# Row tiles for the scores of two attention layers, in a chain of four layers on one core

**Profile.** One profiled execution on the slowest core, in us unless ns is written; L12 is line 12 of the kernel. 1 busy time (PEld: TensorE's weight loads), 2 busy tenths in 40 slices (PEclk: granted clock), 3 DMA queues, 4 the chain that ended last, 5 costly groups with the idle time before them and its releaser, 6 DMA issues. The chain is left out here.

```text
span 4644.9 us, 95069 instructions
## 1 busy us (share of the span) xinstructions
PE 3798.5 (82%) x26947; PEld 3095.3 (67%) x26956; DVE 3261.4 (70%) x8181; ACT 2750.8 (59%) x7032; POOL 1494.4 (32%) x1616
## 2 busy tenths in 40 slices
PE   5999999989998956649999999999999969770039
PEld 4777777777777742337777777777777759670039
DVE  5887888888888857866666666666666546568777
ACT  4666666666666625536666666666666635359743
POOL 3555555555555530003333333333333300000000
PEclk9999999999999977879999999999999989895569
DMA  2111111111111111240010000000010026210433
GB/s 68 37 38 32 34 41 37 34 33 45 33 34 34 35 35 59 75 140 13 26 32 23 23 23 30 28 23 23 23 35 23 14 88 200 65 34 0 149 109 111
DMA packets 193329, 225.44 MB, mean 49 GB/s; under 512 B 20736, under 2 KB 183296, under 8 KB 193024
## 3 DMA queue, kind: packets, MB, share of 16 engines
q1 hardware_dynamic: 188416, 197.41, 13.8%
q10 hardware_dynamic: 4608, 25.17, 1.7%
HBM read 130.23 MB, written 75.50 MB: 44 GB/s over the span
## 5 line engine op out<-in xcount | busy, mean ns | idle before, releaser
L747 POOL TENSOR_TENSOR a_probs<-a_exps,a_inv_sums 128x512 f32<-128x512 f32 x1024 | 1078.1, 1053 | 1547.4 <-DVE a_inv_sums L716 1544.6
L333 ACT COPY a_pT<-a_ps_pT 128x512 f32<-128x512 f32 x1024 | 593.9, 580 | 602.2 <-PE a_ps_pT L485 545.9
L578 ACT ACTIVATE a_exps<-a_scores_masked,a_minus_max 128x256 f32<-128x256 f32 x1024 | 514.3, 505 | 468.5 <-DVE a_minus_max L706 467.5
L485 PE MATMUL a_ps_pT<-c_ident,a_probs 128*128 128x128 f32 x4096 | 621.3, 274 | 22.7 <-POOL a_probs L747 22.4
L485 PEld LDWEIGHTS a_ps_pT<-c_ident,a_probs 128*128 128x128 f32 x4096 | 499.0, 140 | 196.0 <-POOL a_probs L747 69.1
L709 DVE TENSOR_REDUCE a_minus_max<-a_ps_scores 128x2 f32<-128x512 f32 x512 | 353.6, 691 | 359.8 <-PE a_ps_scores L73 315.2
L578 ACT ACTIVATE a_exps<-a_ps_scores,a_minus_max 128x256 f32<-128x256 f32 x1024 | 481.7, 481 | 95.7 <-DVE a_minus_max L709 90.3
L700 DVE CUSTOM_DVE_ANT_0 a_scores_masked<-a_ps_scores,a_mask 128x256 f32<-128x256 f32 x1024 | 394.3, 420 | 170.6 <-PE a_ps_scores L73 97.3
L502 PE MATMUL a_ps_z<-a_pT,a_v 128*32 128x256 f32 (+1 forms) x4096 | 414.6, 388 | 46.0 <-DVE a_zT_lo L722 23.8
L71 PE MATMUL a_ps_scores<-a_k_blocks,a_qT_lo 128*128 128x512 f32 x1024 | 419.1, 409 | 10.2 <-DVEq L705 6.8
L72 PE MATMUL a_ps_scores<-a_k_blocks,a_qT_hi 128*128 128x512 f32 x1024 | 405.7, 396 | 0.0
(11 more groups left out here) (283 smaller groups left out, 11403.2 us busy)
## 6 DMA issues: line engine op xcount, KB each, us to landing
up_dram<-f1u_staged ACTq DMA_DIRECT2D x32, 768.0 KB, 3.9
f1b_up<-up_dram SPq DMA_DIRECT2D x32, 768.0 KB, 4.2
a_ctx<-in_ctx SPq DMA_DIRECT2D x64, 256.0 KB, 2.9
a_k_blocks<-a_kT SPq DMA_DIRECT2D x512, 32.0 KB, 2.0
x<-a_x_new SPq DMA_DIRECT2D x64, 256.0 KB, 2.2
xn<-a_xn_new SPq DMA_DIRECT2D x64, 256.0 KB, 2.2
a_x<-in_x SPq DMA_DIRECT2D x32, 256.0 KB, 2.9
a_x_res<-in_x SPq DMA_DIRECT2D x32, 256.0 KB, 2.8
```

The costliest lines, as they stand in the source:

```text
L333: copy(pT[:, z % ZB, :, j:j + 2, qt * P:(qt + 1) * P], ps_pT[r % 2][:, :, :, :]).then_inc(pT_done, 1)
L485: last = nc.tensor.transpose(ps_pT[r % 2][:, kt, h, :], probs[:, r % PB, h, kt * P:(kt + 1) * P], ident[:])
L578: nc.scalar.activation(exps[:, s % EB, h, :], src[:, h, :], ACT.Exp, bias=minus_max[:, s % SB, h:h + 1], scale=1.0, accum_out=sums[:, s % ...
L747: nc.gpsimd.tensor_tensor(probs[:, r % PB], exps[:, r % EB], inv_sums[:, r % SB, :].unsqueeze(2).broadcast_to([P, 2, S]), ALU.mult).then_i ...
```

**Timings so far.**

| | before |
|---|---|
| time, median of 3 (lowest, highest) | 4647.9 us (4644.9, 4648.55) |
| the profiled execution's own time; span of its profile | 4644.9 us; 4644.9 us |
| TensorE matmul busy (PE) | 3798.5 us, 82% |
| weight loads busy (PEld) | 3095.3 us, 67% |
| VectorE busy (DVE) | 3261.4 us, 70% |
| ScalarE busy (ACT) | 2750.8 us, 59% |
| GpSimd busy (POOL) | 1494.4 us, 32% |

**Computes.**

```python
# attention 0; q = layernorm(x), k = v = ctx_1024
score = jnp.einsum('bhqd,bhkd->bhqk', qh, kh) / scale + mask
z = jnp.einsum('bhqk,bhkd->bhqd', jax.nn.softmax(score, axis=-1), vh)
x = layernorm(z.transpose(0, 2, 1, 3).reshape(B, S, D) @ Wd, g1, be1) + q
return layernorm(jax.nn.relu(x @ W1 + b1) @ W2 + b2 + x, g2, be2)
# attention 1: the same projections, scores (no mask), softmax and z, then
return out @ Wo
# around each: x = x + tanh(gate) * layer(layernorm(x))
```

**Change tried.** The function becomes two, `masked_attention` (attention 0) and `wide_attention` (attention 1). A step now makes one head's scores for all 256 queries; TensorE issues two heads at each even step, as matmuls of 256 columns that contract over 32 rows (attention 0: two heads' width) or 64 rows (attention 1: one head), alternately on two sets of rows. Scores have four PSUM banks, transposes one, granules two. In attention 1 the keys are stored without zeros. In attention 0 each half of a 32-row tile is zeroed by the scale `own_half` at eviction (ScalarE high, VectorE low, in place of DMAs from `kT`), V, z and Wo lose their zero columns and rows, Wq is negated so that a fused minimum gives minus the maximum, b1 is added by a matmul, and H is evicted straight into its halves. The output projection comes in one part (attention 0; before: two) or two (attention 1; before: four).

```diff
 # both layers
-        SC = 2;  MB = 3      # banks of scores, of granules; ps_pT: 2
+    SC = 4                   # granules: 2; ps_pT: 1
-                            matmul_split(nc, ps_scores[s % SC][:, :, :],
-                                         [((qT[0][:, qb, q_tile, c], qT[1][:, qb, q_tile, c]),
-                                           [k_blocks[:, half, q_tile, h0:h0 + 2, :] for half in range(2)])]
-                                         ).then_inc(scores_full, 1)
+                def pair_scores(b, s):       # attention 1; called where s % 2 == 0
...
+                    pe.wait_ge(scores_free, b.at()(STEPS, s - SC + 2))
+                    passes = [(1, 0), (0, 1), (0, 0)]
+                    for qt in range(TT):
+                        for n, (q_half, k_half) in enumerate(passes):
+                            for j in range(2):
+                                rows = slice(j * DH, (j + 1) * DH)
+                                ins = nc.tensor.matmul(ps_scores[(s + j) % SC][:, qt, :],
+                                                       qT[q_half][rows, pair, qt * P:(qt + 1) * P], kT[k_half][rows, pair, :],
+                                                       start=n == 0, stop=n == len(passes) - 1)
+                                if qt == TT - 1 and n == len(passes) - 1:
+                                    ins.then_inc(scores_full, 1)
-                            pe.wait_ge(pT_done, b.at()(STEPS, s - 3 - 1))
+                            pe.wait_ge(pT_done, b.at()(STEPS, s - 3))
 # attention 0: the matmul of pair_scores, its wait, and the order of granules
+                    pe.wait_ge(max_done, b.at()(2 * STEPS, 2 * (s - SC + 2)))
+                                rows_j = slice((row + j) * RT, (row + j + 1) * RT)       # RT = 32
+                                ins = nc.tensor.matmul(ps_scores[(s + j) % SC][:, qt, :],
+                                                       qT[q_half][rows_j, b.par(), tile, qt * P:(qt + 1) * P],
+                                                       k_blocks[k_half][rows_j, b.par(), tile, half, :],
+    granules = [(0, "H2", -2, 1), (1, "H3", -2, 0), (2, "CT", 1, 1), (3, "Y", -2, 0), (4, "K", 1, 1), (5, "Y", -2, 0),
+                (6, "O", -1, 1), (8, "V", 1, 0), (11, "X5", -1, 1), (11, "XT", 1, 0), (13, "Q", 1, 0), (14, "H0", -1, 1),
+                (15, "H1", -1, 0)]
 # attention 0, VectorE
-                                nc.vector.tensor_scalar(minus_max[:, r, :], row_max[:, r, :], -1.0, None,
-                                                        ALU.mult).then_inc(minus_max_done, 1)
+                                    out=scores_masked[:, s % MB, qt, :], in0=ps_scores[s % SC][:, qt, :], in1=minus_mask[:, qt, :],
+                                    scale=1.0, scalar=-LOWEST, op0=ALU.add, op1=ALU.min,
+                                    accum_out=minus_max[:, s % SB, qt:qt + 1]).then_inc(max_done, 1)
-                        nc.vector.tensor_copy(hT[0][:, 2 * g:2 * g + 2, :], hid[:, g % 2]).then_inc(hi[m], 1)
+                        nc.vector.scalar_tensor_tensor(hT[1][:, tiles, :], whole(m), 0.0, raw(hT[0][:, tiles, :]), ALU.max,
+                                                       ALU.subtract).then_inc(done[m], 1)
 # attention 0, TensorE: O over 2 tiles of z (before: 4), V 256 wide (before: 512), b1
+                        nc.tensor.matmul(out[:, j * S:(j + 1) * S], b1_rows[:, c], ones[:, :], start=True, stop=False)
 # attention 1, K and Q: one eviction of 128 partitions each (before, K: two of 64, into k_blocks)
+                    nc.scalar.copy(destination(m, 0), whole(m)).then_inc(hi[m], 1)
```

More of the change, by code:

```diff
@@ L145, in run_bodies, with masked_attention @@
         body(Body(0, n, n, count))
-def attention_layer(nc, prefix, x_in, ctx_in, x_out, xn_out, w, gate, absmax, ident, eps_tile, minus_half, dh, ffn):
-    HPT = P // dh
-    QT = H // HPT
[L158 to L185, removed]
+def masked_attention(nc, prefix, x_in, ctx_in, x_out, xn_out, w, gate, absmax, ident, eps_tile, minus_half):
+    DH = 16
+    RT = 32
+    HPT = P // DH
+    ROWS = P // RT
+    QT = H // HPT
+    STEPS = H
+    ZT = H // HPT
+    EB, PB, SB, MB, ZB = 2, 4, 4, 4, 2
+    SC = 4
+    granules = [(0, "H2", -2, 1), (1, "H3", -2, 0), (2, "CT", 1, 1), (3, "Y", -2, 0), (4, "K", 1, 1), (5, "Y", -2, 0),
+                (6, "O", -1, 1), (8, "V", 1, 0), (11, "X5", -1, 1), (11, "XT", 1, 0), (13, "Q", 1, 0), (14, "H0", -1, 1),
+                (15, "H1", -1, 0)]
+    LN_X, LN_O, LN_Y, LN_OUT, ADD_XN, ADD_B2 = (4, 10), (7, 8), (6, 9), (14, 15), 9, 13
     parts = {}
@@ L197, in attention_layer @@
         split = lambda name, shape: (t.sb(name + "_hi", shape, F32R), t.sb(name + "_lo", shape, F32R))
[L198 to L207, removed]
+        wq, wk, wv, wo = (split(name, [P, DT, D]) for name in ("wq", "wk", "wv", "wo"))
+        w1, w2 = split("w1", [P, DT, FF]), split("w2", [P, FT, D])
+        minus_mask = t.sb("minus_mask", [P, TT, S])
+        b1_rows, ones = t.sb("b1_rows", [P, FF], F32R), t.sb("ones", [P, S], F32R)
+        rows = {n: t.sb(n, [P, D]) for n in ("b2", "g1", "be1", "g2", "be2")}
+        own_half = t.sb("own_half", [P, 2])
+        v = t.sb("v", [P, 2, TT, H // 2, 4, DH])
         with ExitStack() as inner:
             ti = Tiles(nc, inner, prefix + "w")
[L212 to L215, removed]
+            names = ["Wq", "Wk", "Wv", "Wo", "W1", "W2"]
+            dst = {"Wq": wq, "Wk": wk, "Wv": wv, "Wo": wo, "W1": w1, "W2": w2}
+            stage = {n: ti.sb("stage_" + n, [P, FT, D] if n == "W2" else [P, DT, FF] if n == "W1" else [P, DT, D]) for n in names}
+            stage_b1, b1_lo = ti.sb("stage_b1", [P, FF]), ti.sb("b1_lo", [P, FF], F32R)
             loaded = {n: ti.sem("loaded_" + n) for n in names}
-            rows_loaded, zeroed, hi_ready, scaled = (ti.sem(x) for x in ("rows_loaded", "zeroed", "hi_ready", "scaled"))
+            (rows_loaded, mask_loaded, b1_loaded, b1_zeroed, b1_hi_ready, b1_lo_ready, b1_lo_placed, hi_ready, scaled) = (
+                ti.sem(x) for x in ("rows_loaded", "mask_loaded", "b1_loaded", "b1_zeroed", "b1_hi_ready", "b1_lo_ready",
+                                    "b1_lo_placed", "hi_ready", "scaled"))
             with nc.Block() as block:
@@ L221, in _ @@
                 def _(sp):
-                    for n in ("Wq", "Wk", "Wv"):
+                    for n in names:
                         sp.dma_start(stage[n][:], w[n].rearrange("(k p) n -> p k n", p=P)).then_inc(loaded[n], 16)
[L224 to L239, removed]
@@ new lines, in _ @@
+                    sp.dma_start(stage_b1[0:1, :], w["b1"].unsqueeze(0)).then_inc(b1_loaded, 16)
+                    sp.dma_start(minus_mask[:], w["mask"].rearrange("a b (t p) k -> p (a b t) k", p=P)).then_inc(mask_loaded, 16)
+                    for n in rows:
+                        sp.dma_start(rows[n][:], w[n].partition_broadcast(P)).then_inc(rows_loaded, 16)
+                    sp.wait_ge(b1_lo_ready, 1)
+                    sp.dma_start(raw(b1_rows[1:2, :]), raw(b1_lo[0:1, :])).then_inc(b1_lo_placed, 16)
@@ L241, in _ @@
+                    sp.wait_ge(rows_loaded, 16 * len(rows))
+                    sp.wait_ge(b1_lo_placed, 16)
+                @block.gpsimd
+                def _(pool):
+                    nc.gpsimd.memset(raw(b1_rows[:]), 0.0).then_inc(b1_zeroed, 1)
+                    nc.gpsimd.memset(raw(ones[:]), 1.0)
+                    nc.gpsimd.memset(v[:], 0.0)
                 @block.vector
                 def _(dve):
[L243 to L246, removed]
@@ L250, in _ @@
                     dve.wait_ge(scaled, 1)
[L251 to L259, removed]
-                        dve.wait_ge(hi_ready, n + 1)
-                        nc.vector.tensor_tensor(lo, src, raw(hi), ALU.subtract)
+                    for n, name in enumerate(names):
+                        dve.wait_ge(loaded[name], 16)
+                        nc.vector.tensor_copy(dst[name][0][:], stage[name][:]).then_inc(hi_ready, 1)
+                        dve.wait_ge(hi_ready, n + 1)
+                        nc.vector.tensor_tensor(dst[name][1][:], stage[name][:], raw(dst[name][0][:]), ALU.subtract)
@@ new lines, in _ @@
+                    dve.wait_ge(b1_loaded, 16)
+                    dve.wait_ge(b1_zeroed, 1)
+                    nc.vector.tensor_copy(b1_rows[0:1, :], stage_b1[0:1, :]).then_inc(b1_hi_ready, 1)
+                    dve.wait_ge(b1_hi_ready, 1)
+                    nc.vector.tensor_tensor(b1_lo[0:1, :], stage_b1[0:1, :], raw(b1_rows[0:1, :]), ALU.subtract).then_inc(b1_lo_ready, 1)
+                    dve.wait_ge(mask_loaded, 16)
+                    nc.vector.tensor_scalar(minus_mask[:], minus_mask[:], -1.0, None, ALU.mult)
@@ L271, in attention_layer @@
[L271 to L279, removed]
@@ L291, in attention_layer @@
-        ps_scores = [t.ps(f"ps_scores{i}", [P, 2, S]) for i in range(SC)]
-        ps_pT = [t.ps(f"ps_pT{i}", [P, TT, 2, P]) for i in range(2)]
```

(185 more changed lines are left out.)

569 lines of the change are left out of this document (422 added, 147 removed).

**Effect.** The edit cost 4.4% of the run time.

The changed kernel takes 4853.95 us (median of 4; 4846.88 to 4865.72), before 4648.23 us: a ratio of 1.0444, 95% interval 1.0431 to 1.0457. It is slower by 206 us; 353 us less were forecast.

The account below looks back on a forecast made before the run. The prediction took TensorE to bound both attentions. Its terms, 128 + 128 + 56 + 30 + 10, gave about 350 us less and a time of 4295 us, with a range of 4150 to 4440 us.

Parts of the forecast that it names:

- TensorE bounds both attentions: TensorE busy 1267 of 1300 us in attention 1 and 1176 of 1300 us in attention 0; the change takes work from it.
- Row tiles: Score matmuls of both attentions: a step takes 0.69 us before, 0.25 us less after; 128 us in each layer over 512 steps.
- 56 us for fewer columns in attention 0: Attention 0: matmuls without zero columns and rows save 24 of 256 columns a batch, b1 adds 8; 56 us in 32 batches.
- VectorE's relief: Attention 0: VectorE loses the negation and the cast of H, so it doesn't become the limit; 30 us of shorter TensorE waits.
- Less zero filling: At the starts of both attentions: less zero filling gives some 10 us.
- The way to a slower kernel that was named: Row tiles run singly, fewer banks stall TensorE every step: 0.1 us for each of 1024 steps, near 4750 us; chance of slower 0.06.

**Why the prediction was wrong.**

The main cause: the rewritten order of attention 0 leaves TensorE without granules (the projections of neighbouring batches that fill its steps) in steps 7, 9, 10 and 12 of a batch, just where GpSimd and VectorE hold up the softmax. It waits there for up to 2.7 us at a time, its clock falls to 1.2 GHz (mean 0.82 of full speed, before 0.99), and a batch takes 59.1 instead of 51.2 us. With the same work in another order, granules in steps 7 to 10 and a part of the layer norms later, the kernel took 4531.0 us, 323 us less than the changed one and 2.7% less than before. With 38 useless matmuls a batch in steps 9 to 12 the clock came back to 0.96 and the kernel took 4717.0 us. Both idle time and clock count: an estimate from TensorE's busy time (47.6 us a batch in the changed kernel, 41.7 us with the spread order) puts 6 of the 11 us a batch that the spread order wins on the clock and 5 on idle time; no run separates the two.

Point by point:

- That TensorE bounds both attentions, so that work taken from it comes off the time: this is the step that failed. It read a share of busy time from a schedule that filled every step, and carried it to one with gaps. The new list of granules was in the diff and wasn't held against the passes of GpSimd and VectorE. In attention 0 TensorE's busy time fell from 90% to 81%: the work went, but waits of 232 us in 1,200 us (before 105 us) and the lower clock took more than it gave. Even with the order repaired only 122 of the forecast 353 us came out (82 us in attention 0, 39 us in attention 1), and 4531.0 us would lie above the range of 4150 to 4440 us.
- The clock had no term at all. The Trainium skill, "TensorE: Matmul & The Clock Gate" (What's actually happening), says that the clock is halved unless recent work keeps it up. The trace agrees: the granted clock is at its half from 1001.2 to 1014.8 us, it fell 0.6 us into a wait of 2.67 us, and four transposes behind that wait take 1.12 instead of 0.63 us.
- Row tiles (matmuls on two sets of the array's rows) run together and save 0.25 us a step: right in mechanism and size. A pair of heads takes 0.90 instead of 1.38 us, 0.24 us a step. But of 0.24 us only 39 us / 512 = 0.08 us a step came out in attention 1. Beside that stand 31.5 us in 13 turns of the loop in which TensorE is idle with nothing that the profile shows in its way (0.08 us a step), and a clock of 0.98 instead of 1.00; no run separates what each of them took. With the old attention 0 ahead of it the same code gained nothing: 4653.8 us against 4650.1 us.
- 56 us for fewer columns in attention 0: the trace has the matmuls as forecast, 12 fewer for V, 12 fewer for the output projection and 8 more for b1 a batch. What they brought by themselves no run shows.
- VectorE's relief, 30 us of shorter waits for TensorE: this came out the other way. VectorE's busy time in attention 0 fell from 80% to 58%, in part because a batch takes longer (41.1 to 34.1 us a batch). But TensorE's waits for VectorE rose from 76 to 137 us in 1,200 us. Most of the rise is a wait at the loop's turn, once in two batches: 6.0 to 7.5 us for the feed-forward part's hidden values (before, the longest wait is 2.6 us), and the wait for the normalised x, 30.9 instead of 6.8 us. The spread order keeps most of the wait at the turn (up to 6.6 us), and no run takes it out alone.
- Less zero filling, 10 us: absent. Attention 0's first probabilities come at 59.4 instead of 60.4 us, and from its last ones to attention 1's first it took 424.8 us, before 419.9 us.
- The way to a slower kernel that was named, row tiles one after the other and waits for the fewer banks in every step, had the right sign by the wrong road. The tiles do run together: with one head's matmuls issued after the other's a pair took 1.25 us and the kernel 4928.3 us. And the loss isn't spread over the steps but lies in a stretch of each batch and at the loop's turn. With the same number of banks and spread granules the kernel is faster than before.

**What to carry to other kernels.**

When work is taken from the bounding engine of a pipeline with a hand-made order, hold the new order step by step against the engines that run beside it: where the bounding engine has nothing queued and another has its longest passes, it will wait there. Here several such waits close together (4.9 us idle in 7.7 us) went with half the clock on TensorE for 14 us. If matmuls that nobody reads make the kernel faster, as they did here by 137 us, idle time of TensorE costs clock, and the order deserves a look before the amount of work.

**What the runs showed of the hardware.**

- Going from full-array matmuls to row tiles and back takes 0.22 and 0.21 us from start to start (3000.89 to 3001.11, 3001.80 to 3002.01 us in the changed kernel's timeline), where 0.12 us is usual: some 0.2 us more for a pair of heads.
- A single wait of 2.6 us needn't cost clock. The kernel before waits that long for VectorE once in two batches of attention 0, and from 900 to 1,600 us its clock is 1.00 (up to 839 us it fell briefly at several of them); in the changed kernel, with 2.67 us and three shorter waits within 7.7 us, the clock was halved for 13.6 us.
- At the loop's turn VectorE is idle for 4.2 and 1.6 us with nothing that the profile shows in its way; in the kernel before the longest such wait there is 2.2 us. With the same VectorE code and useless matmuls for TensorE in steps 9 to 12 it is 2.7 us. The Trainium skill, "Runtime: NRT & Kernel Launch" (Instruction fetch mechanics), says that a taken branch can force a fetch of instructions before work goes on. The page of the profile fits that, but doesn't show it: instruction queue q8 moved 165 packets after and 44 before; which packet belongs to which wait wasn't settled.
- VectorE's normalisation of x in attention 0 takes 1,293 ns after (502 ns before), now that GpSimd's layer norm passes always run beside it. The same instruction takes 0.40 us in the kernel before and with the spread order where no large GpSimd pass runs beside it, and 0.76 us in the changed kernel with GpSimd's four passes cut to 4 features.
